# Attention: the order of the transposes, the second key unit and the output product

**Trace summary.** One profiled execution on the slowest core, in us unless ns is written; L12 is line 12 of the kernel. 1 busy time (PEld: TensorE's weight loads), 2 busy tenths in 40 slices (PEclk: granted clock), 3 DMA queues, 4 the chain that ended last, 5 costly groups with the idle time before them and its releaser, 6 DMA issues. The chain is left out here.

```text
span 986.3 us, 32438 instructions
## 1 busy us (share of the span) xinstructions
PE 881.8 (89%) x10928; PEld 744.1 (75%) x10928; DVE 732.0 (74%) x2217; ACT 629.3 (64%) x1352; POOL 500.6 (51%) x584
## 2 busy tenths in 40 slices
PE   6899899999999999999999999999855999999800
PEld 5688788888888887888888788888744888888700
DVE  3986778788887878888787888877755666666438
ACT  3678576686776767677676767768513556666525
POOL 3612445364644536464454646443453777777720
PEclk7999999999999999999999999999876999999955
DMA  9100101010010101101010110000013333333259
GB/s 282 38 24 2 37 11 38 5 37 22 26 32 11 37 5 37 32 17 35 8 37 5 40 32 14 24 8 18 10 33 102 111 105 106 102 107 104 74 198 331
DMA packets 55856, 56.69 MB, mean 57 GB/s; under 512 B 7383, under 2 KB 48769, under 8 KB 55809
## 3 DMA queue, kind: packets, MB, share of 16 engines
q1 hardware_dynamic: 46192, 37.01, 12.8%
q0 software_dynamic: 8704, 17.97, 5.0%
q10 hardware_dynamic: 913, 1.15, 0.3%
HBM read 32.76 MB, written 23.36 MB: 57 GB/s over the span
## 5 line engine op out<-in xcount | busy, mean ns | idle before, releaser
L735 ACT ACTIVATE pr<-pr 128x512 f32<-128x512 f32 x128 | 80.7, 631 | 192.3 <-DVE pr L1246 192.3
L856 PE MATMUL bank<-cTh,Ah 128*128 128x256 f32 x584 | 183.0, 313 | 14.9 <-DVE cTl L1232 7.9
L645 POOL DMA_INDIRECT mixed<-kf,ix_i x144 | 139.8, 971 | 56.5 <-issue 35.3
L678 ACT ACTIVATE kf<-bank 128x512 f32<-128x512 f32 x256 | 154.2, 604 | 6.2 <-PE bank L860 4.1
L860 PE MATMUL bank<-cTh,Al 128*128 128x256 f32 x512 | 146.1, 285 | 0.0
L857 PE MATMUL bank<-cTl,Ah 128*128 128x256 f32 x512 | 145.6, 284 | 0.0
L552 POOL DMA_INDIRECT slots<-zrow,slot_ix x120 | 121.5, 1013 | 34.2 <-issue 28.2
L489 POOL TENSOR_TENSOR idle_p<-half 128x1 f32<-128x1 f32 x114 | 40.4, 354 | 192.0 <-DVE slot_ix L1341 163.4
L1256 DVE TENSOR_TENSOR pr<-pr,ri 128x512 f32<-128x512 f32 x128 | 132.1, 1032 | 4.4
L856 PEld LDWEIGHTS bank<-cTh,Ah 128*128 128x128 f32 x584 | 112.7, 193 | 29.6 <-issue 17.9
L983 PE MATMUL bank<-wo_s,oT 128*128 128x128 f32 x1024 | 127.4, 278 | 2.4 <-ACT oT L731 2.4
(11 more groups left out here) (197 smaller groups left out, 1938.1 us busy)
## 6 DMA issues: line engine op xcount, KB each, us to landing
kf<-slots SPq DMA_DIRECT2D x72, 130.0 KB
xs<-in_x_dram SPq DMA_DIRECT2D x16, 256.0 KB
c_in<-in_ctx_dram SPq DMA_DIRECT2D x16, 256.0 KB, 3.0
kf<-mixed SPq DMA_DIRECT2D x8, 512.0 KB, 5.0
vf<-mixed SPq DMA_DIRECT2D x8, 512.0 KB, 5.2
out_dram<-xs SPq DMA_DIRECT2D x16, 256.0 KB, 4.3
mixed<-kf,ix_i POOLq DMA_INDIRECT x144
slots<-zrow,slot_ix POOLq DMA_INDIRECT x120, 2.4
```

Of the source, the lines that this page charges most:

```text
L645: pool.indirect_dma_start(out=mixed, out_offset=bass.IndirectOffsetOnAxis(ap=ix_i[buf][:, j:j + 1], axis=0), in_=y_sb[buf][:, j, :], in_of ...
L678: act.activation(kfs[par][:, 2 * u:2 * u + 2, :], ring[gr.bank(name)].rearrange("p (h t) -> p h t", h=2), ACT.Copy).then_inc(act_ev, 1)
L856: pe.matmul(ps, lh, rh, start=True, stop=False)
```

**Old kernel.**

| What | Value |
| --- | --- |
| time, median of 3 runs | 987.0 us (986.75 to 987.83) |
| time of the profiled execution | 988.03 us |
| span of the profiled execution | 986.3 us |
| TensorE busy | 881.8 us (89%) |
| VectorE busy | 732.0 us (74%) |
| ScalarE busy | 629.3 us (64%) |
| GpSimd busy | 500.6 us (51%) |
| TensorE busy from 200 to 300, 300 to 400, 400 to 500, 500 to 600 us | 98.50, 98.17, 98.18, 98.34 us |
| granted TensorE clock in these stretches | 1.00 |

**Task.**

```python
x = x + xattn(layernorm(x), ctx, ctx, Wq, Wk, Wv, Wo, bo, mask)
x = x + ffn(layernorm(x), ln_g, ln_b, rW, rb, W1, b1, W2, b2)

def xattn(q, k, v, Wq, Wk, Wv, Wo, bo, mask):
    qh, kh, vh = split_heads(q @ Wq), split_heads(k @ Wk), split_heads(v @ Wv)
    dots = einsum('bhid,bhjd->bhij', qh, kh) * 64 ** -0.5
    dots = where(mask | causal, -max, dots)
    out = einsum('bhij,bhjd->bhid', softmax(dots), vh)
    return merge_heads(out) @ Wo + bo

def ffn(x, ...):
    z = layernorm(x) * ln_g + ln_b
    w = top-2 of softmax(z @ rW + rb), normalized
    return x + sum over e of w[e] * (gelu(z @ W1[e] + b1[e]) @ W2[e] + b2[e])
```

**Modification.** On TensorE the output product moves from behind the first key unit to in front of it, and the first half of the transposes moves from in front of the second key unit to behind it, next to the second half. The ring's order and ScalarE's order of copies follow.

```diff
@@ pair_units
-    return p + [v[0], k[0], t[0], k[1], t[1]] + routing + [k[2], k[3], v[1]] + o + (["RL"] if i == 2 else [])
+    return p + [v[0], k[0], k[1], t[0], t[1]] + routing + [k[2], k[3], v[1]] + o + (["RL"] if i == 2 else [])
@@ ScalarE, group
                     if keyed:
                         key_unit(gr, f"K{i}0")
-                    if not (first and i == 0):
-                        t_unit(gr, f"T{i}0", n - 1, 0)
                     if keyed:
                         key_unit(gr, f"K{i}1")
                     if not (first and i == 0):
+                        t_unit(gr, f"T{i}0", n - 1, 0)
                         t_unit(gr, f"T{i}1", n - 1, 1)
@@ TensorE, group
                     value_unit(gr, f"V{i}0", i)
+                    if not (first and i < 2):
+                        project(n - 2, gr.done(f"O{i - 1}1", 0) if i else kept.done("O31", 0))
                     if keyed:
                         if i % 2 == 0:
                             pe.wait_ge(dve_ev, gr.done(f"P{i}", 1))
                         key_unit(gr, f"K{i}0")
-                    if not (first and i < 2):
-                        project(n - 2, gr.done(f"O{i - 1}1", 0) if i else kept.done("O31", 0))
-                    if not (first and i == 0):
-                        t_half(gr, f"T{i}0", n - 1, 1 - par, 0)
                     if keyed:
                         key_unit(gr, f"K{i}1")
                     if not (first and i == 0):
+                        t_half(gr, f"T{i}0", n - 1, 1 - par, 0)
                         t_half(gr, f"T{i}1", n - 1, 1 - par, 1)
```

**Outcome.** The edit saved 1.3% of the run time.

The kernel with the change took 974.15 us (median of 4 runs, 972.39 to 976.35) against 986.88 us (985.28 to 987.83) for the kernel before on the same chip: a ratio of 0.9874 with a 95% interval of 0.9848 to 0.9900, 12.7 us less. The profiled execution took 973.10 us, its span was 971.3 us.

A forecast was written before the change was run, and what follows sets the result against it. TensorE was taken to bound the attention loop; removing the cTl wait, 15 x 0.49 = 7.4 us, plus a little from pair 0, with boundaries cancelling, led to 980.0 us, range 976.0 to 987.0 us.

The forecast's parts named there:

- the bound: Attention loop, 200 to 600 us: TensorE busy about 98 of every 100 us, so only its gaps or longer boundaries matter.
- the cover: Before the first key unit of pairs 0 and 2: the output product (1.8 us) hides the cTl wait, without waiting for oT.
- only gains slack: VectorE gets the output product one key unit earlier; claimed to gain slack and nothing more, no size given.
- reordered boundaries cancel: Expected: a boundary behind the output product, similar to the one between transposes, goes away; no net cost given.
- the strongest danger: Transposes behind transposes: 0.09 us in 63 pairs, 5.7 us; 992.7 us if the cTl wait also returned; slower: chance 0.10.
- pair 0 can add a little: cTl wait before pair 0's first key unit: its removal may add a small, unsized gain to the sum.
- 15 x 0.49 = 7.4 us: Pair 2's first key unit: 0.17 us lost overlap and 0.32 us idle, 0.49 us removed in each of 15 groups.
- one long wait set aside as a peculiarity: TensorE's list of waits for cTl: 2.7 us of 7.9 us in one wait, mentioned but given no term.

**Why the prediction was right in its cause and too small in its size.**

**The main cause.** TensorE bounds the loop (before, it was busy for 393 us of the 400 us from 200 to 600 us), and before the change it stood still twice in a group of four pairs, in pairs 0 and 2, until VectorE had written the low part of the new context (cTl) for the first key unit. Putting the output product (1.7 us) in front of that key unit covers the wait. With the output product moved alone the kernel took 971.94 us; with the transposes moved alone 988.0 us; with nothing reordered on TensorE, but cTl written earlier by VectorE, 977.06 us; the kernel before took 987.9 us beside these three. A steady group took 42.91 us before, 42.07 us with the change, 42.11 us with the early cTl alone and 42.08 us with the change and the early cTl together. So the wait for cTl is the cause of the steady gain of 0.84 us a group, and the transposes have no part in it. Of the 12.7 us that the change gained, the twelve steady groups account for 10.1 us and the loop's first group, where the longest wait for cTl fell from 2.67 to 1.01 us, for 2.6 us.

**Right: the bound and the cover.** The prediction said that only TensorE's gaps count, and that the output product hides the wait for cTl without beginning to wait for oT. Both held: the waits for cTl fell from 15 to 2, the waits for oT stayed (2.4 us before, 2.6 us after). With the output product moved in pairs 0 and 2 alone, a group took 42.10 us: the cover is enough.

**Incomplete: VectorE "only gains slack".** The prediction gave VectorE nothing to do with the gain. But the earlier output product of pair 1 took away a wait of VectorE (0.75 us in the kernel before) and let it write pair 2's cTl 0.73 us earlier against TensorE. That alone removes pair 2's wait: with the output product moved in pairs 1 and 3 only, where it covers nothing, pair 2 fell from 11.63 to 11.06 us, while pair 0 stayed at 9.89 us, and the kernel took 978.81 us. In the whole change the two ways overlap, so this adds nothing to the steady sum. In the last group it does: in the kernels in which the output product of the odd pairs was moved, the last pair with scores came 8.7 us behind the one before, in the others 9.4 us. TensorE waits there for the routing rows of GpSimd, which start from x: 1.06 us in the kernel before, 0.36 us in the kernel after.

**Right: reordered boundaries cancel.** It named as the strongest danger that transposes behind transposes would cost 0.09 us a pair, 5.7 us in all, and expected a similar boundary to go away. With the transposes moved alone the ratio was 1.0000 (0.9986 to 1.0015) and a group 42.90 us: nothing lost, nothing gained. Both halves of the expectation show in a pair without a wait. Side by side the two halves of the transposes took 0.79 us there, against twice 0.36 us before; the output product, now followed by key products, took 1.71 us from its start to theirs, against 1.78 us with transposes behind it.

**Wrong: the size, 980.0 us forecast with 976.0 us as the lower end, 974.15 us measured.** The term that was mis-sized is "pair 0 can add a little". The sum was made from pair 2's wait alone, 15 x 0.49 = 7.4 us. Pair 2 did bring 7.4 us, though otherwise than worked out, so that this agreement is luck: about 0.56 us in each of twelve groups and 0.67 us in the loop's first. Pair 0, which the sum put at next to nothing, brought 5.2 us: about 0.27 us in each of twelve groups, 3.2 us, and 1.9 us in the loop's first group.

Pair 0's part was in the trace and does not show in the list of waits. The kernel before, TensorE's timeline, pair 0:

```profile
417.02 0.40 PE L860 MATMUL bank<-Vh,cTl 128*128 128x512 f32 x1
417.42 0.38 PE L856 MATMUL bank<-cTh,Ah 128*128 128x256 f32 x1
417.63 0.28 PE L857 MATMUL bank<-cTl,Ah 128*128 128x256 f32 x1
417.75 0.28 PE L860 MATMUL bank<-cTh,Al 128*128 128x256 f32 x1
```

No wait is printed, since the value product's modelled end (417.42) meets the key product's start. Yet the two starts are 0.40 us apart instead of the 0.23 us of an undisturbed pair, 0.17 us lost. And the next start is 0.21 us later instead of 0.12 us: behind a gap the first product takes 0.09 us more. Together that is 0.26 us, the difference that pair 0 shows (9.89 against 9.63 us in most groups). The same restart belongs to pair 2: the 0.49 us that the prediction found and some 0.08 us of restart give the 0.57 us that a pair lost there (11.63 against 11.06 us). The prediction counted the gap and left out the restart; that it also counted 15 groups hid this: of the 15 waits on the list only 13 are those of a pair 2, one is pair 0's at the loop's entry and one lies ahead of the loop.

**Wrong: one long wait set aside as a peculiarity.** The list of waits had 2.7 us in a single wait, and the prediction did not carry it into the sum. It is pair 0 of the loop's first group, and the change shortened it. First the kernel before, TensorE's timeline:

```profile
115.44 0.58 PE L856 MATMUL bank<-cTh,Ah 128*128 128x256 f32 x1 [2.67 <-DVE cTl L1232]
115.81 0.41 PE L857 MATMUL bank<-cTl,Ah 128*128 128x256 f32 x1
116.02 0.41 PE L860 MATMUL bank<-cTh,Al 128*128 128x256 f32 x1
...
119.47 0.60 PE L955 MATMUL bank<-ident,pr 128*128 128x128 f32 x4
```

Then the kernel after:

```profile
117.87 0.38 PE L855 MATMUL bank<-cTh,Ah 128*128 128x256 f32 x1 [1.01 <-DVE cTl L1230]
118.09 0.28 PE L856 MATMUL bank<-cTl,Ah 128*128 128x256 f32 x1
118.20 0.28 PE L859 MATMUL bank<-cTh,Al 128*128 128x256 f32 x1
```

The wait fell from 2.67 to 1.01 us, and the pair from 13.99 to 12.05 us. The other kernels bear it out: with the output product moved in pair 0 this pair took 12.05 to 12.50 us in four kernels, without that 13.47 to 15.77 us in four. What makes cTl so late there is VectorE, which stands still for 2.7 us shortly before it writes cTl, in the kernel after as well (2.79 us). The kernel before, VectorE's timeline:

```profile
112.75 0.87 DVE L1167 BATCH_NORM_STATS2 st<-xs 128x6 f32 x4 [2.69 <-issue]
```

The profile names nothing that VectorE waits for, and no run shows why it stands still.

**What stays open.** Outside the loop the two profiled executions differ by 2.45 us at the start and 3.9 us at the end, in opposite directions. No run isolated these; the same products stand there in the same order. Both also move without a gain: with the transposes moved alone the first scores started at 28.69 us (27.60 us before) and the stretch behind the last took 282.45 us (285.32 us before), and the time was that of the kernel before. The runs of one kernel spread over 1 to 8 us, so the difference of some 2 us between the kernel with the output product moved alone and the full change is not read as an effect.

**What to carry to other kernels.**

Where the bounding engine has independent work to hand (here the output product, whose input was already there), put it between two units of which the second waits for a slower engine; or move that engine's write forward, which was worth the same in the steady loop. Look also at what that engine itself waits for a pair earlier: freeing it there can bring the late write forward. Read what a wait costs from start to start, with the product behind it, and compare with an undisturbed place: in this profile the printed wait left out the overlap that is lost (0.17 us) and the restart (0.09 us), and it was missing where the gap was no longer than the overlap.

**What the runs showed that was not expected.**

The long wait for cTl at the loop's entry cost more than its length in the kernel before. The six key products and the output product behind it took 4.03 us, from 115.44 to 119.47 us, against 2.50 us in an undisturbed pair (427.16 to 429.66 us). The granted clock, TensorE alone, first the kernel before and then the kernel after (stretch, us, busy (xproducts), clock, DMA share, GB/s):

```profile
115.40:119.50 4.10, 4.07 (x23) 0.61 0.26 80
```

```profile
114.90:119.40 4.50, 3.49 (x29) 1.00 0.40 124
```

Behind the 2.67 us of standing still the clock was at 0.61 for 4.1 us, mostly its lower level of 1.2 GHz, and key products started 0.21 us apart; behind 1.01 us it stayed at its full 2.4 GHz, and they started 0.12 us apart. At this place all eight kernels agree: behind waits of 1.99 to 3.09 us the key products started 0.21 us apart (four kernels), behind 0.79 to 1.38 us 0.12 us apart (four kernels with the output product moved in pair 0). So a wait made shorter also took away slow products behind it. The pair gained no more than 1.94 us all the same, as other waits of TensorE came in (0.34 us for ScalarE's copy of kf and 0.20 us for its copy of pT). The Trainium skill, "TensorE: Matmul & The Clock Gate", section "What's actually happening", says that activity releases the throttle and idleness brings it back; the trace agrees, with 0.61 behind the longer wait. The same page of the Trainium skill, section "Wait — 56ns, not 53.3ns?", gives the pace of streamed products in the slow state as their columns divided by 1.2 GHz, an estimate of 0.213 us for 256 columns; the trace agrees with 0.21 us.

The clock also fell behind the last group, where the change orders nothing anew: from 708 to 717 us it was 0.62 in the kernel before, and from 697 to 708 us 1.00 in the kernel after. One output product there took 3.78 us before and 2.05 us after. With the change and VectorE's earlier cTl together it took 3.48 us, so the slower clock there comes with the change too and is not read as its effect; what decides it there stays open.
